# Turned row maxima moved to the score banks, and unread matmuls added in two stages, in an eight-core attention kernel

## The diff under test

In `attend_a` a turn writes into the ring of score banks, as one more entry in the order of scores, and ScalarE instead of VectorE copies it out; the psM rotation then holds maxima and outputs only. Turn 0 stands behind block 9, two unread matmuls (`keep_busy`) follow each block ahead of the loop from block 5 on (before: one, from block 6 on), two more stand in each of steps 1 to 3, and 4 and 8 stand around the last turned output. In the second attention with `hf` 0, one or two unread 128x512 matmuls stand behind each of the last turns and first maxima.

```diff
@@ -759,7 +759,7 @@
     LEAD = 14
-    FIRST_TURN = 10
+    FIRST_TURN = 9
     TURN = 4
@@ -767,21 +767,31 @@
     SPARE = 6
-    SPARE_FROM = 6
+    SPARE_FROM = 5
+    SPARE_EACH = 2
...
         out = [("max", g + LEAD)] if g + LEAD < TOTAL else []
-        if (g + TURN) % KB == 0 and 0 < (g + TURN) // KB < 2 * NPAIR:
-            out.append(("turn", (g + TURN) // KB))
         if at == OUT and i > 0:
...
-    ahead = [("max", u) for u in range(FIRST_TURN + 1)] + [("turn", 0)] + [("max", u) for u in range(FIRST_TURN + 1, LEAD)]
+    def turn_behind(g):
+        G, rest = divmod(g + TURN, KB)
+        return G if rest == 0 and 0 < G < 2 * NPAIR else None
+
+    ahead = [("max", u) for u in range(LEAD)]
     uses = ahead + [e for g in range(TOTAL) for e in events(g)] + [("out", NPAIR - 1)]
     number = {e: r for r, e in enumerate(uses)}
+
+    scored = [("turn", 0)]
+    for g in range(TOTAL):
+        scored += [("score", g, h) for h in range(2)]
+        if turn_behind(g) is not None:
+            scored.append(("turn", turn_behind(g)))
+    taken = {e: n for n, e in enumerate(scored)}
@@ -847,7 +857,7 @@
-                sp.wait_ge(use_done, number["turn", G] + 1)
+                sp.wait_ge(exp_done, taken["turn", G] + 1)
                 for h in range(2):
@@ -871,7 +881,7 @@
                 else:
-                    pool.wait_ge(use_ready, number["turn", G - 1] + 1)
+                    pool.wait_ge(s_ready, taken["turn", G - 1] + 1)
                 pool.wait_ge(m_split, 5 * G + 1)
@@ -885,7 +895,7 @@
                 if has_near(g):
-                    pool.wait_ge(exp_done, 2 * g + 2)
+                    pool.wait_ge(exp_done, taken["score", g, 1] + 1)
                     cols = kb % 4 * P
@@ -923,14 +933,26 @@
+            def take_turned(G):
+
+                n = taken["turn", G]
+                act.wait_ge(s_ready, n + 1)
+                if G > 0:
+                    act.wait_ge(m_loaded, 32 * G)
+                nc.scalar.activation(mT[:], psS[n % 3][0:3 * NT, 0:P // 2].bitcast(BF16), ACT.Copy).then_inc(exp_done, 1)
+
+            take_turned(0)
             for g in range(TOTAL):
...
                 for h in range(2):
-                    act.wait_ge(s_ready, 2 * g + h + 1)
+                    n = taken["score", g, h]
+                    act.wait_ge(s_ready, n + 1)
                     if h == 0 and g >= RING:
...
                         act.wait_ge(pv_done, g - RING + 1)
-                    nc.scalar.activation(prob[:, g % RING, h, :], psS[(2 * g + h) % 3][:], ACT.Exp).then_inc(exp_done, 1)
+                    nc.scalar.activation(prob[:, g % RING, h, :], psS[n % 3][:], ACT.Exp).then_inc(exp_done, 1)
+                if turn_behind(g) is not None:
+                    take_turned(turn_behind(g))
                 if at == LAG - 1 and i > 0:
@@ -955,13 +977,6 @@
                                 ALU.min).then_inc(m_split, 1)
-
-            def take_turned(G):
-
-                dve.wait_ge(use_ready, number["turn", G] + 1)
-                if G > 0:
-                    dve.wait_ge(m_loaded, 32 * G)
-                v.tensor_copy(mT[:], buffer_of(("turn", G))[0:3 * NT, 0:P // 2].bitcast(BF16)).then_inc(use_done, 1)
@@ -988,8 +1003,6 @@
                     maximum(which)
-                elif kind == "turn":
-                    take_turned(which)
                 else:
@@ -1026,7 +1039,7 @@
                     pe.wait_ge(m_loaded, 32 * (2 * i + half) + 32)
-                n = 2 * g + h
+                n = taken["score", g, h]
                 if n >= 3:
@@ -1058,10 +1071,11 @@
+                n = taken["turn", G]
                 pe.wait_ge(m_split, 5 * G + 5)
-                pe.wait_ge(use_done, number["turn", G] - 1)
-                mm.transpose(buffer_of(("turn", G))[:, 0:P // 2].bitcast(BF16), mparts[:], t["identb"][:])\
-                  .then_inc(use_ready, 1)
+                if G > 0:
+                    pe.wait_ge(exp_done, n - 2)
+                mm.transpose(psS[n % 3][:, 0:P // 2].bitcast(BF16), mparts[:], t["identb"][:]).then_inc(s_ready, 1)
@@ -1077,7 +1091,7 @@
-                pe.wait_ge(exp_done, 2 * g + 2)
+                pe.wait_ge(exp_done, taken["score", g, 1] + 1)
                 pe.wait_ge(near_done, nears(g))
@@ -1098,25 +1112,16 @@
-            def other(e):
-                kind, which = e
-                if kind == "turn":
-                    turn_max(which)
-                elif kind == "out":
-                    turn_out(which)
-
             pe.wait_ge(consts, 16 * A_CONSTS)
-            for e in ahead:
-                if e[0] == "max":
-                    free_for(e[1])
-                    max_score(e[1], 0)
-                    max_score(e[1], 1).then_inc(use_ready, 1)
-                    if e[1] >= SPARE_FROM:
-                        keep_busy(psS[0][:], 0)
-                else:
-                    other(e)
-            if SPARE:
-                keep_busy(psS[1][:], 1, SPARE)
+            for u in range(LEAD):
+                free_for(u)
+                max_score(u, 0)
+                max_score(u, 1).then_inc(use_ready, 1)
+                if u == FIRST_TURN:
+                    turn_max(0)
+                if u >= SPARE_FROM:
+                    keep_busy(psS[2][:], 1, SPARE_EACH)
+            keep_busy(psS[2][:], 1, SPARE)
             last = number["out", NPAIR - 1]
@@ -1128,19 +1133,27 @@
                             ins.then_inc(use_ready, 1)
-                    elif SPARE and u not in (TOTAL, TOTAL + 1, TOTAL + 2, TOTAL + 3):
-                        if h == 0 and u == TOTAL + 4:
+                    elif u >= TOTAL + 2:
+                        if h == 0 and u == TOTAL + 2:
                             pe.wait_ge(use_done, last - 1)
...
                     values(g - LAG)
-                for e in events(g):
-                    other(e)
+                elif g < LAG and g > 0:
+                    keep_busy(psO[:], 0, SPARE_EACH)
+                if turn_behind(g) is not None:
+                    turn_max(turn_behind(g))
+                for kind, which in events(g):
+                    if kind == "out":
+                        turn_out(which)
             for g in range(TOTAL - LAG, TOTAL):
                 values(g)
+            pe.wait_ge(exp_done, len(scored))
+            keep_busy(psS[0][:], 0, 4)
             turn_out(NPAIR - 1)
+            keep_busy(psS[0][:], 0, 8)
@@ -1276,6 +1289,12 @@
+def unread_b(nc, t, out, count):
+
+    for _ in range(count):
+        nc.tensor.matmul(out, t["identh"][:], t["qa"][:, 0, 0:512], start=True, stop=True)
+
+
 def max_scores_b(nc, t, pe, hf, n, k):
@@ -1456,16 +1475,28 @@
                     project_tile(nc, t, pe, hf, i + 1, j)
+                elif not hf and i == NT - 1 and j < 2:
+                    pe.wait_ge(s[("q_normed", "k_hi")[j]], NT - 1)
+                    unread_b(nc, t, t[f"psM{j}"][:, 0:W], 2)
+                elif not hf and j == 0:
+                    pe.wait_ge(s["v_lo"], NT - 1)
+                    unread_b(nc, t, t["psO0"][:], 2)
             if i == NT - 1:
...
         max_scores_b(nc, t, pe, hf, 0, 0)
+        if not hf:
+            unread_b(nc, t, t["psO0"][:], 2)
         out_step(2)
         turn(NT - 1, 1)
+        if not hf:
+            unread_b(nc, t, t["psO0"][:], 2)
         out_step(3)
...
         out_step(4)
-        max_scores_b(nc, t, pe, hf, 0, 1)
-        max_scores_b(nc, t, pe, hf, 0, 2)
+        for k in (1, 2):
+            max_scores_b(nc, t, pe, hf, 0, k)
+            if not hf:
+                unread_b(nc, t, t["psO0"][:], 1)
         if last_out:
@@ -1730,6 +1761,8 @@
             max_scores_b(nc, t, pe, hf, h, k)
+            if not hf and k not in (USES - 2, USES - 1):
+                unread_b(nc, t, t["psO0"][:], 1)
             if last_out and step <= NT:
```

## The computation

```python
x = x + attn_a(layernorm(x), w_qkv, w_proj, b_proj)     # x: 4 x 1024 x 128
x = x + ffn(layernorm(x), ...)
x = x + attn_b(layernorm(x), ...)
x = x + ffn(layernorm(x), ...)

def attn_a(x, ...):
    attn = einsum('bhid,bhjd->bhij', q, k) * Dh ** (-0.5) + phi_bias(L)
    out = einsum('bhij,bhjd->bhid', softmax(attn), v)
    return out @ w_proj + b_proj

def attn_b(x, ...):
    q = l2norm(q) * q_scale ; k = l2norm(k) * k_scale   # two null keys joined to k
    sim = einsum('bhid,bhjd->bhij', q, k) * 8 + slopes * bias
    attn = softmax(where(causal, -max, sim))
    return einsum('bhij,bhjd->bhid', attn, v) @ Wout
```

## Where the time went without the edit

| what | value |
|---|---|
| median of 3 runs | 631.64 us |
| lowest and highest | 630.96 and 636.08 us |
| the profiled execution's own time | 627.93 us |
| span of its slowest core (7) | 626.1 us, granted clock 0.873 |
| span of core 3 | 613.3 us, granted clock 0.908 |
| busy on core 7: TensorE, VectorE, ScalarE, GpSimd | 547.2, 468.4, 420.2, 299.9 us |

### Its profile

The page is one execution under the profiler, slowest core; times in us unless marked ns, Lnnn a source line. Parts: engine busy times, 40 slices in busy tenths (PEclk is TensorE's granted clock), DMA queues, the critical chain, the costliest instruction groups (busy, mean ns, idle before and its releaser), DMA issues. The chain is left out here.

```text
span 626.1 us, 16281 instructions; the slowest of 8 cores (613.3 to 626.1 us)
## 1 busy us (share of the span) xinstructions
PE 547.2 (87%) x6376; PEld 342.5 (55%) x6376; DVE 468.4 (75%) x857; ACT 420.2 (67%) x823; POOL 299.9 (48%) x417
## 2 busy tenths in 40 slices
PE   4389899899899987868878999999989899999965
PEld 2112333333333333554445898898447788989844
DVE  4687888898898514865986788884997689896374
ACT  3507777887787852644863787789678288889551
POOL 4124635634635630703761655554683265655163
PEclk9656998998898999797775788888899799999997
DMA  4411101111101019104263000000256100000700
GB/s 114 146 42 52 37 10 41 45 47 48 43 21 35 10 27 343 34 1 88 52 114 73 2 3 3 4 2 2 61 92 129 18 4 4 4 3 4 247 23 18
DMA packets 30156, 32.05 MB, mean 51 GB/s; under 512 B 7293, under 2 KB 24839, under 8 KB 29455
## 3 DMA queue, kind: packets, MB, share of 16 engines
q1 hardware_dynamic: 29913, 30.81, 19.4%
q10 hardware_dynamic: 168, 0.20, 0.1%
HBM read 21.63 MB, written 1.84 MB: 37 GB/s over the span
## 5 line engine op out<-in xcount | busy, mean ns | idle before, releaser
L933 ACT ACTIVATE aa_prob<-aa_psS 128x512 f32<-128x512 f32 x256 | 140.5, 598 | 56.5 <-PE aa_psS L1033 54.0
L945 DVE TENSOR_REDUCE aa_mx<-aa_psM 128x2 f32<-128x1024 f32 x128 | 149.6, 1219 | 24.3 <-PE aa_psM L1041 23.9
L1778 ACT ACTIVATE tb_hi<-b_psS 128x512 f16<-128x512 f32 x144 | 87.4, 607 | 39.1 <-PE b_psS L1674 33.8
L1830 POOL TENSOR_TENSOR tb_lo<-tb_full,tb_hi 128x512 f16<-128x512 f32 x64 | 73.9, 1156 | 78.0 <-ACT tb_full L1778 77.7
L1335 DVE TENSOR_REDUCE tb_nm<-b_psM 128x1 f32<-128x512 f32 (+7 forms) x128 | 92.7, 753 | 18.0 <-PE b_psM L1312 15.8
L1673 PE MATMUL b_psS<-tb_qa,tb_ka 128*128 128x128 f16 x576 | 94.7, 232 | 1.3 <-DMA tb_qb<-tb_turned 0.3
L1041 PE MATMUL aa_psM<-aa_k,aa_q 48*128 48x512 bf16 x256 | 77.5, 435 | 20.1 <-DVE aa_mx L945 10.7
L1674 PE MATMUL b_psS<-tb_qb,tb_kb 94*128 94x128 f16 x576 | 94.7, 232 | 0.0
L1033 PE MATMUL aa_psS<-aa_q,aa_k 51*128 51x512 bf16 x256 | 87.9, 411 | 0.6 <-ACT aa_prob L933 0.6
L1778 ACT ACTIVATE tb_full<-b_psS 128x512 f32<-128x512 f32 x144 | 87.3, 606 | 0.0
L1708 PE MATMUL b_psO<-tb_v,tb_hi 128*128 128x65 f16 x576 | 70.0, 199 | 0.9 <-POOL tb_lo L1830 0.9
(11 more groups left out here) (255 smaller groups left out, 1093.5 us busy)
## 6 DMA issues: line engine op xcount, KB each, us to landing
tw<-in_tw_dram SPq DMA_DIRECT2D x2, 2048.0 KB, 12.1
perm<-in_perm_dram SPq DMA_DIRECT2D x8, 256.0 KB, 3.0
tb_kb<-tb_ka SPq DMA_DIRECT2D x8, 256.0 KB, 4.5
tb_ka<-tb_ka SPq DMA_DIRECT2D x8, 256.0 KB, 4.2
tb_qa<-in_tw_dram SPq DMA_DIRECT2D x1, 2048.0 KB, 9.5
tb_ka<-in_tw_dram SPq DMA_DIRECT2D x1, 2048.0 KB, 14.8
parts<-pa_parts SPq DMA_DIRECT2D x3, 512.0 KB, 2.9
tb_qb<-tb_qa SPq DMA_DIRECT2D x6, 256.0 KB, 3.5
```

The costliest lines, as they stand in the source:

```text
L933: nc.scalar.activation(prob[:, g % RING, h, :], psS[(2 * g + h) % 3][:], ACT.Exp).then_inc(exp_done, 1)
L945: v.tensor_reduce(mx[:, part, :, tile], buffer_of(("max", u))[:].rearrange("p (h q) -> p h q", h=2), AX.X, ALU.max, negate=True).then_inc( ...
L1778: a.activation(to[:, r, :], psS[(par + u) % 2][:], ACT.Exp).then_inc(s["exp_done"], 1)
L1830: p.tensor_tensor(lo[:, r, :], full[:, r, :], hi[:, r, :], ALU.subtract).then_inc(s["lo_pool"], 1)
```

## Measured

Faster: a run takes 4.3% less time than it did.

The changed kernel took 0.9568 of the time before, 95% interval 0.9524 to 0.9612: about 604 us against 632, 4.3% faster. The prediction was 624 us. These figures use the two executions of the changed kernel that took 603.9 and 604.6 us; the other two took 614.4 and 644.8 us, with some of their cores at a lower granted clock.

A forecast was written before the change was run, and what follows sets the result against it. The change was taken to act where TensorE is the longest chain or at its lower clock. Start 2 to 3 us, turns 3, second projection 3: 8 us, so 631.6 - 8 = 624 us, range 617 to 632.

The forecast's parts named there:

- the size of the turns: First attention's loop: turns moved to the score ring save 5 us of waits, less 2 us for ScalarE: 3 us.
- The 13.7 us: Loop's turns: 10.0 us of waits in front plus 3.7 us for VectorE to free a psM buffer; third to half saved.
- the 5 us: Loop's turns: the saving taken, a third to half of 13.7 us of waits, before ScalarE's part.
- The 2 us for ScalarE: Loop's turns: deducted for 16 small copies on ScalarE, with a ring slot lost for each.
- The start: Ahead of the loop: filling TensorE's gaps brings the full clock some microseconds earlier, worth 2 to 3 us.
- the way to slower: Unread matmuls at half clock before needed work: about 4 us before loop, about 3 later; 639 us, chance 0.08.
- The second projection: At 320 to 340 us: higher clock shortens TensorE's work; VectorE's reductions and row transfers stay: 3 us.

## Looking back

### Why the kernel became faster by more than was predicted

**The main cause.** The first attention's maxima go through two buffers, TensorE filling one while VectorE reduces the other. Before, every eighth step a turned maximum took one of the two buffers. TensorE then waited for the buffer in front of the turn, and could fill the block behind it only when VectorE had reduced the block ahead of it; VectorE in turn stood idle until that block was written. Two steps around a turn took 3.47 us instead of 2.47 at every second turn, and 4.00 us or more instead of 3.24 at nearly all others. Over the loop's 15 turns that is 14.4 us on core 3, and the loop of 128 steps fell from 178.2 to 163.0 us there. With the turns sent through the score banks but their place in the rotation kept, the loop took 179 us or more again and the kernel 1.0012 times the time before (0.9948 to 1.0077). With the turns moved and no unread matmul added, the loop took 161.4 to 163.6 us on the six cores that had the full clock, and 177.5 and 178.4 on two whose clock was 0.84.

**The step that failed: the size of the turns.** The prediction took 3 us for them: a third to half of 13.7 us of waits in front of the turn, less 2 us for ScalarE's copies. That moving the turns out of the rotation frees it was right; the size was not: the loop gave 15.2 to 19.5 us. What the term left out is the block behind the turn.

- It counted only the waits at the turn itself. The same list had the maxima's weight loads waiting for VectorE 13 times, 10.4 us, and their matmuls 13 times, 6.5 us, and each of these stands at the block behind a turn. There the block's first matmul started 0.89 us late, 13 times: some 11.6 us that were at nothing in the sum. A use that takes one buffer out of a rotation of two is paid for in front of it and behind it.
- The 13.7 us are 10.0 us of weight loads and 3.7 us of matmuls in the same gaps, partly the same time twice. TensorE's matmuls stood idle only about 4 us in front of the turns, so the 5 us that the prediction took for this part came near, and by luck.
- The 2 us for ScalarE were not too much: after the change seven scores waited 3.6 us for ScalarE, against one of 0.6 us before. They are the ones behind the turns where ScalarE also copies an output. No run takes ScalarE's part away alone.

An estimate from these counts is 4 us in front of the turns and 11.6 behind them, less 3.6 for ScalarE, 12 us; it agrees with the 12 to 13.5 us that stay lost when the gaps are filled and the waits left.

VectorE's copy itself counts little: put back without the wait, it made the loop of the changed kernel about 1 us longer.

**A second part, left out of the sum: the clock.** On core 3 the granted clock was 0.96 on average at 58 to 198 us before and 1.00 after. What TensorE did ahead of one dip, in half microseconds of the kernel before:

```profile
116.00:116.50 0.50, 0.33 (x3) 0.00 (x0) 0.50 (x1) 0.50 (x2) 0.50 (x2) 1.00 0.49 123
116.50:117.00 0.50, 0.05 (x1) 0.08 (x1) 0.50 (x2) 0.50 (x2) 0.50 (x2) 1.00 0.66 131
117.00:117.50 0.50, 0.48 (x2) 0.10 (x2) 0.50 (x1) 0.40 (x1) 0.50 (x2) 1.00 0.70 176
117.50:118.00 0.50, 0.01 (x2) 0.01 (x2) 0.50 (x2) 0.48 (x1) 0.50 (x1) 1.00 0.75 283
118.00:118.50 0.50, 0.50 (x3) 0.10 (x3) 0.06 (x1) 0.12 (x1) 0.50 (x2) 0.76 0.05 16
118.50:119.00 0.50, 0.50 (x5) 0.20 (x8) 0.13 (x1) 0.17 (x1) 0.50 (x1) 0.50 0.00 0
```

TensorE, the first figure behind each stretch's length, is nearly idle around the turn at 116.9 us while VectorE, the third, is busy all the time, and then the clock goes to 0.50 (1.2 GHz). The Trainium skill (TensorE: Matmul & The Clock Gate, section "A second HAM failure mode: psum-queue depth-cycling") tells of a kernel that goes back and forth between the two clocks because TensorE idles briefly as it cycles through PSUM buffers; the trace agrees, 0.96 with the waits and 1.00 without. With the gaps filled by unread matmuls and the waits left, the clock stayed at 0.99 to 1.00 and the loop fell by only 1.7 to 6.6 us. So the clock is the smaller part: 12 to 13.5 us are the waits themselves.

**The start: wrong in sign.** The prediction took 2 to 3 us from an earlier full clock. TensorE did become fuller (4.85 instead of 3.57 of 5 us at 35 to 40 us), but the clock rose later, not earlier: it was 0.50 until 58 us, where the kernel before had 0.79 at 56 to 58 us. The first score came 18.2 us behind the first maximum block instead of 16.7 on core 3, and 1.5 to 1.7 us later by this measure on every core; with the turns moved and none of the added matmuls it took 16.2 to 16.3. What the prediction named as the way to slower, unread matmuls at half clock in front of needed work, is what happened here, at some 1.6 of the 4 us it put there.

**The second projection: right in part on the clock, wrong on the time.** The prediction took 3 us for a higher clock while the second attention's first projection ends. The clock rose from 0.50 to 0.88 and 0.67 in two stretches of 10 us, but the stage from the first maximum to the first exponential took 16.8 to 18.4 us, against 16.9 to 17.2 before, and 16.9 to 17.2 with the turns moved and none of the unread matmuls added. What holds the stage is in part the row transfers: in the changed kernel TensorE stood 2.07 us in front of one block until a transfer of key rows had landed, and soon behind it, at 315 to 318 us, the clock was 0.50 to 0.52. There the unread matmuls cost 0.42 to 0.43 us each.

```profile
313.43 0.43 PE L1329 MATMUL b_psM<-tb_kc,tb_qb 91*128 91x512 f16 x2 [2.07 <-DMA tb_kc<-tb_ka]
```

**What is not shown to be the change's.** In the profiles, the first head loop of the second attention took 92.9 us on core 7 and 92.8 on core 6 before, at a granted clock of 0.81, and 83.9 after. Cores 0 to 5 took 84.1 to 85.0 before, and kernels with the moved turns had 92 us there on other cores. Those 9 us are part of the measured 4.3%, but no run ties them to the change: cores whose mean clock over the span was below 0.89, a sign of such a stretch, are in each of the 23 recorded executions of the kernel before, in two of four of the changed kernel, and in all 12 of two variants with the moved turns. So a part of the distance to the prediction may be luck. On cores 0 to 5, which had no such stretch in either profile, the gain is 10.8 to 19.8 us: 613.3 to 602.5 on core 3, 618.6 to 598.8 on core 0, 614.8 to 601.3 in the median of cores 0 to 3.

### What to carry to other kernels

A small, rare use that shares a rotation of two buffers with the main stream can cost nearly a whole step each time, not its own length: here 0.75 to 1.00 us, of a step of 1.11 us, for a matmul of 0.22 us. Look for the waits of the main stream one place behind it, and compare how many times each wait occurs; where two matmuls otherwise run side by side, the list shows less than the loss. Before trying to fill its gaps, give such a use another place to land, here a ring of three banks, and look for the wait it brings there; filling kept the clock here and left the wait. Unread matmuls should be added only where something shows that the clock follows them: here, in front of needed work at 1.2 GHz, they made the first score 1.6 us later.

### What the runs showed of the hardware

A full TensorE did not bring the full clock at once: in the changed kernel it was busy 16.00 of 16 us at 40 to 56 us on core 3, at a granted clock of 0.50, and 0.86 came only at 58 to 60 us. And a granted clock of about 0.81 can stand through a whole loop in which TensorE is hardly ever idle:

```profile
345.00:415.00 70.00, 69.88 (x1199) 62.88 (x1198) 58.67 (x109) 55.93 (x122) 38.73 (x60) 0.81 0.01 3
```

That is core 7 of the kernel before, in the first head loop of the second attention (92.9 us); core 3 of the changed kernel had 1.00 in the same loop, with TensorE busy 69.09 of 70 us at 330 to 400 us. The low clock came to different cores in different executions; what brings it on was not tried.
